# A four-layer graph network: reordering the queues at the seam into its last stage

## The edit

The SyncE queue issues the store of the row tile 2m-2 (m = 31) after the first loads of the last stage instead of ahead of them. In the first four steps (n < 4) and from n = T on, ScalarE's copy of the transposed attention (`turned3`) and the high half (`agg_hi3`) of layer 2 come sooner, ahead of the relu of the hidden half and partly of the norm. On VectorE, the reciprocal (`after_exp`) of tile 0 and the low half (`agg_lo`) of layer 2 come sooner, and the splits of two weight matrices, a natural transpose and the diagonals of layer 3 move: `weights_lo(2)` ahead of step 2, `weights_lo(3)` from the end of step 3 to the end of step 4, the diagonals to behind `h1_lo`. The computation is the same.

```diff
--- before.py
+++ after.py
@@ -1140,7 +1140,7 @@
                         store_halves(2 * p - 2, 0)
                     if fresh(p + 2):
                         load_dots(2 * p + 5)
-                    if pair(p - 1):
+                    if pair(p - 1) and not (isinstance(p, int) and p == PAIRS - 1):
                         store_natural(2 * p - 2, 0)
 
                 run(sp, step, first=0)
@@ -1191,6 +1191,7 @@
                 sp.wait_ge(att_stored, 4 * 32)
                 load_split(0, 0)
                 load_natural(0, 0)
+                store_natural(2 * m - 2, 0)
                 sp.wait_ge(agg_done, 4 * PAIRS)
                 sp.dma_start(gamma_row[:], gamma.partition_broadcast(P)).then_inc(rows_loaded, 16)
                 sp.wait_ge(terms_ready, NV * (T - EARLY))
@@ -1622,20 +1623,29 @@
                     if live(n, 6):
                         ge(act, res_stored, 16 * (n - 6))
                         normalise3(g3.norm, n - 6, g3.z[:], res[:], g3.x_ready)
+                    sparse = isinstance(n, int) and (n < 4 or n >= T)
                     if live(n, 2):
                         prob3(g2, n - 2)
-                    if live(n, -2):
+                    if sparse and live(n, 2):
+                        turned3(g2, n - 2)
+                    if isinstance(n, int) and n == 2:
+                        agg_hi3(g2, n - 2)
+                    if live(n, -2) and not sparse:
                         h1_relu(n + 2, r + 2)
                     if live(n, 1):
                         ge(act, g2.z_ready, n - 4)
                         normalise3(n_1, n - 1, z1[:], x2[(r - 1) % R][:], x2_ready)
-                    if live(n, 2):
+                    if sparse and live(n, 2) and n != 2:
+                        agg_hi3(g2, n - 2)
+                    if live(n, -2) and sparse:
+                        h1_relu(n + 2, r + 2)
+                    if live(n, 2) and not sparse:
                         turned3(g2, n - 2)
                     if live(n, -2):
                         h1_hi(n + 2, r + 2)
                     if live(n, 4):
                         g3.att.act_exp(nc, act, n - 4)
-                    if live(n, 2):
+                    if live(n, 2) and not sparse:
                         agg_hi3(g2, n - 2)
                     if live(n, 4):
                         prob3(g3, n - 4)
@@ -1941,16 +1951,15 @@
                         peak(g2, n - 2)
                     if live(n, 5):
                         agg_lo(g3, n - 5)
-                    if live(n, 1):
+                    if isinstance(n, int) and n == 2:
+                        after_exp(g2, n - 2)
                         second_norm(n - 1)
-                    if live(n, 2):
+                        agg_lo(g2, n - 2)
+                        natural(T - 2, 0)
+                    elif live(n, 1):
+                        second_norm(n - 1)
+                    if live(n, 2) and not (isinstance(n, int) and n == 2):
                         after_exp(g2, n - 2)
-                    if isinstance(n, int) and n == 2:
-                        weights_lo(2)
-                        natural(T - 2, 0)
-                        for s in range(2):
-                            dve.wait_ge(g2.v_spread, s + 1)
-                        diagonals(g3, 3)
                     if live(n, 4):
                         scores(g3, n - 4)
                         leaky(g3, n - 4)
@@ -1959,11 +1968,17 @@
                         residual(g2, n - 3, x2[(r - 3) % R][:])
                         stats(g2, n - 3)
                         g2.norm.dve_mean(nc, dve, n - 3, g2.x_ready)
+                    if isinstance(n, int) and n != 2 and (n < 4 or n >= T) and live(n, 2):
+                        agg_lo(g2, n - 2)
                     if live(n, -2):
                         h1_lo(n + 2, r + 2)
+                    if isinstance(n, int) and n == 2:
+                        for s in range(2):
+                            dve.wait_ge(g2.v_spread, s + 1)
+                        diagonals(g3, 3)
                     if live(n, 4):
                         after_exp(g3, n - 4)
-                    if live(n, 2):
+                    if live(n, 2) and not (isinstance(n, int) and (n < 4 or n >= T)):
                         agg_lo(g2, n - 2)
                     if live(n, 5):
                         residual(g3, n - 5, x3[(r - 5) % R][:])
@@ -1973,6 +1988,7 @@
                         out_elu(T - 1)
                     if isinstance(n, int) and n == 3:
                         natural(T - 1, 1)
+                    if isinstance(n, int) and n == 4:
                         weights_lo(3)
 
                 m = PAIRS - 1
@@ -2000,6 +2016,7 @@
                 second_norm(0)
                 h1_lo(3, 3)
                 first_norm(1, 1)
+                weights_lo(2)
                 run3(dve, step3)
 
             @block.tensor
```

## What the kernel has to compute

```python
# layer 0: adjacency aggregation and a linear map
x = _layernorm(x + _L0_gnn_ref(x, adj, L0_gnn_W, L0_gnn_b), axis=-1)
# layer 1: 4-head attention, elu, one-head attention W_out, elu, then a feed-forward part
#   out = elu(_gat_heads(h, adj, W_out, a_out))
#   y = relu(out @ w1 + b1) @ w2 + b2 + out ; y = layernorm(y) * ln_gamma + ln_beta
x = _layernorm(x + _L1_gnn_ref(x, adj, ...), axis=-1)
# layers 2 and 3: single-head attention on x @ W, slope 0.2
#   logits = leaky(e_src + e_dst), masked; attn = softmax; out = attn @ (x @ W)
x = _layernorm(x + _L2_gnn_ref(x, adj, ...), axis=-1)
x = _layernorm(x + _L3_gnn_ref(x, adj, ...), axis=-1)
```

## Baseline

| | |
|---|---|
| Time, median of 3 runs | 3121.06 us (3119.86 to 3123.91) |
| Time of the profiled execution | 3124.28 us |
| Span of the profiled execution | 3122.6 us |
| TensorE busy (matmul) | 3046.7 us, 98% |
| VectorE busy | 2335.3 us, 75% |
| ScalarE busy | 1728.5 us, 55% |
| GpSimd busy | 2020.5 us, 65% |
| TensorE on the chain that ended last | 74% of the span |

### Its profile

The page is one execution under the profiler, slowest core; times in us unless marked ns, Lnnn a source line. Parts: engine busy times, 40 slices in busy tenths (PEclk is TensorE's granted clock), DMA queues, the critical chain, the costliest instruction groups (busy, mean ns, idle before and its releaser), DMA issues.

```text
span 3122.6 us, 65130 instructions
## 1 busy us (share of the span) xinstructions
PE 3046.7 (98%) x19337; PEld 2667.7 (85%) x19337; DVE 2335.3 (75%) x4889; ACT 1728.5 (55%) x4261; POOL 2020.5 (65%) x2773
## 2 busy tenths in 40 slices
PE   8999989999999999999999999999799999999997
PEld 6888878888888888888898888888688888888885
DVE  6777656777777777777777777775688888888886
ACT  3333335555555555555555555553467676776675
POOL 5666635565665656666565666651488888888886
PEclk9999999999999999999999999999899999999999
DMA  5555411112111111211111111112533323332320
GB/s 189 187 180 180 153 55 33 49 45 56 34 54 47 50 51 44 50 40 54 47 47 54 44 46 45 54 44 61 170 91 101 93 91 94 101 101 91 101 75 31
DMA packets 307718, 244.48 MB, mean 78 GB/s; under 512 B 149952, under 2 KB 215488, under 8 KB 307648
## 3 DMA queue, kind: packets, MB, share of 16 engines
q1 hardware_dynamic: 295872, 218.47, 23.9%
q10 hardware_dynamic: 9216, 16.78, 1.4%
q0 software_dynamic: 2560, 8.39, 0.8%
HBM read 159.68 MB, written 83.89 MB: 78 GB/s over the span
## 4 chain that ended last, share of the span: by engine, by line
PE 74%; issue 6%; POOL 4%; DVE 1%; ACT 1%; SPq 0%; DMA 0%; POOLq 0%; ACTq 0%; DVEq 0%
PE wop L2046 23%; PE hp L2032 19%; PE wop L47 10%; PE hp L2190 5%; PE hp L47 5%; PE agg L2015 4%; PE shared L2054 2%; PE shared L2157 2%; PE agg L2157 2%; POOL w_first L1236 1%; PE shared L248 1%; POOL g_terms L1304 1%; PE smallp L200 1%; POOL cols L389 0%; PE smallp L148 0%
## 5 line engine op out<-in xcount | busy, mean ns | idle before, releaser
L1236 POOL TENSOR_TENSOR w_first<-xd,v_row 128x512 f32<-128x512 f32 x480 | 678.4, 1425 | 401.9 <-DMA xd<-x_scratch 298.5
L2032 PE MATMUL hp<-yT_hi,big_hi 128*128 128x256 f32 x2048 | 594.4, 290 | 0.0
L2032 PE MATMUL hp<-yT_hi,big_lo 128*128 128x256 f32 x2048 | 579.3, 283 | 0.0
L2032 PE MATMUL hp<-yT_lo,big_hi 128*128 128x256 f32 x2048 | 579.0, 283 | 0.0
L2046 PE MATMUL wop<-big_hi,hT_hi 128*128 128x512 f32 x1024 | 424.4, 414 | 0.4 <-ACT v_row L1420 0.4
L1721 DVE TENSOR_TENSOR hT_lo<-ex,hT_hi 128x512 fp32r<-128x512 f32 x256 | 250.8, 980 | 209.6 <-ACT hT_hi L1395 209.6
L2046 PE MATMUL wop<-big_hi,hT_lo 128*128 128x512 f32 x1024 | 401.8, 392 | 0.0
L2046 PE MATMUL wop<-big_lo,hT_hi 128*128 128x512 f32 x1024 | 400.1, 391 | 0.0
L2032 PEld LDWEIGHTS hp<-yT_hi,big_hi 128*128 128x128 f32 x2048 | 392.1, 191 | 7.6 <-DVE yT_lo L1704 0.7
L2032 PEld LDWEIGHTS hp<-yT_lo,big_hi 128*128 128x128 f32 x2048 | 392.1, 191 | 3.1 <-issue 0.2
L2032 PEld LDWEIGHTS hp<-yT_hi,big_lo 128*128 128x128 f32 x2048 | 392.2, 191 | 0.0
(11 more groups left out here) (217 smaller groups left out, 7995.3 us busy)
## 6 DMA issues: line engine op xcount, KB each, us to landing
x0f<-in_x_turned SPq DMA_DIRECT2D x64, 256.0 KB, 2.7
xt<-in_x SPq DMA_DIRECT2D x64, 256.0 KB, 2.9
x_scratch<-w_first ACTq DMA_DIRECT2D x64, 256.0 KB, 2.3
xa<-x_scratch SPq DMA_DIRECT2D x64, 256.0 KB, 2.7
att_hi_scratch<-att_hi SPq DMA_DIRECT2D x64, 256.0 KB, 2.0
att_lo_scratch<-who SPq DMA_DIRECT2D x64, 256.0 KB, 2.0
att_hi<-att_hi_scratch SPq DMA_DIRECT2D x64, 256.0 KB, 3.6
att_lo<-att_lo_scratch SPq DMA_DIRECT2D x64, 256.0 KB, 4.3
```

The lines of the kernel that those rows point to most:

```text
L1236: nc.gpsimd.tensor_tensor(terms[:, k % TR, :], xd[:], v_row[:, k, :], ALU.mult).then_inc(terms_ready, 1)
L2032: ins = nc.tensor.matmul(hp[half][:, s * 2 * P:(s + 1) * 2 * P], a, b, start=c == 0 and i == 0, stop=c == KC - 1 and i == 2)
```

## On the chip

The edit hardly moved the run time (-0.17%).

| | Before | With the change |
|---|---|---|
| Time, median of 22 runs each | 3123.76 us (3119.86 to 3126.52) | 3117.63 us (3115.34 to 3121.83) |
| Ratio to before, 95% interval | | 0.9983 (0.9977 to 0.9988) |
| Time of the profiled execution | 3124.28 us | 3116.35 us |
| Span of the profiled execution | 3122.6 us | 3114.5 us |

The kernel is faster by 0.17%, 3.7 to 7.2 us by the interval; the medians differ by 6.1 us. The prediction had counted 10.3 us from 3121.06 us; with more runs the median of before is 3123.76 us. A gain within 0.2% had been given a chance of 0.19.

A forecast was written before the change was run, and what follows sets the result against it. TensorE has no idle time in the steady parts, so only about 2181 to 2270 us and the last steps can gain. 3.3 + 3.0 + 2.5 + 1.5 + 0.5 = 10.8 us, rounded down: 3110.8 us, range 3104.5 to 3117.5.

The forecast's parts named there:

- the early orders of step 2: Step 2, VectorE: work ahead of the low half moves behind it, low half about 7 us sooner; 3.0 us gain kept.
- the early orders in the last steps: Last steps of the kernel: the change can act there too, for a gain of 0.5 us.
- The store behind the loads: Loads after 2179 us: first wait of 5.9 us disappears, second load moves forward by less; about 3.3 us gain.
- The last weight split: The 4.38 us weight split on VectorE moves out of the way of the following step; 2.5 us gain.
- Slow clock: TensorE's granted clock, 0.88 and 0.83 in two 20 us windows: less slow clock gives about 1.5 us.
- The strongest way to the other side: Step 3: ScalarE's turned copy waits for TensorE's transpose, delaying relu and row tile 4 us; kernel 3128 us; slower: 0.05.

## Afterwards

### Why the prediction was right on the direction and wrong on the size

The forecast was 10.3 us faster (10.8 us by its sum); 6.1 us were measured (3123.76 to 3117.63 us, ratio 0.9983, interval 0.9977 to 0.9988). The time lies 0.13 us above the range. The base alone could explain that: the forecast started from 3121.06 us, a median of three runs, and 22 runs gave 3123.76 us. The real miss is the size of the gain. It was expected in two stretches, the seam (about 108 us, from the last products of layer 1's attention to step 5 of the last stage) and the last steps. Two steps of the prediction failed: the early orders of step 2, given 3.0 us, brought 0.4 us (not clear of zero), and the early orders in the last steps, given 0.5 us of gain, cost 2.3 us.

The main cause of the gain is the move of one weight split, `weights_lo(3)`, from the end of step 3 to the end of step 4 of VectorE's list. Alone it took the kernel from 3123.08 to 3118.07 us (ratio 0.9986, interval 0.9977 to 0.9995); the whole change without it took 3124.00 us beside 3121.72 us (1.0007, 0.9998 to 1.0016), no gain. That the rest brought nothing there fits its parts: moving the row store behind the loads gains alone (0.9991) about what the new order at the end loses (1.0010). At the old place it ran for 4.38 us directly ahead of the residual sum `y` of the next tile and of that step's scores, and TensorE waited 1.41 us for the bank that `y` frees and 1.81 us for the probabilities. At the new place both waits are gone. TensorE needs the split weights only in step 5.

Term by term:

- **The store behind the loads, 3.3 us forecast: right in mechanism and about in size.** Alone it gained 2.8 us (ratio 0.9991, interval 0.9982 to 1.0000, so up to nothing). In the trace of the whole change the first load went out 7.0 us earlier and its wait of 5.9 us vanished, but the second load went out only 3.6 us earlier, and the wait for it grew from 1.8 to 5.2 us. The prediction had sized this step by the second load, on the chain of waits, and not by the 5.9 us, and that was right.
- **The orders of step 2, 3.0 us forecast: wrong.** All early orders of steps 2 and 3 without the last weight split gave 3122.70 us beside 3123.08 us (ratio 1.0001, 0.9992 to 1.0010). The prediction had the low half of layer 2 come 7 us sooner, because all that VectorE ran ahead of it would move behind it. With these orders alone it came 3.1 us sooner, and TensorE's wait for it fell from 2.9 to 1.4 us. The waits for the turned copy and the probabilities fell by 2.2 us more, but 1.2 us came back at the loads and 0.6 us at GpSimd's diagonals, so the seam's idle time fell by only 1.9 us. One item had been misread: the weight split of step 2 does not move behind the low half but to a place ahead of step 2, directly in front of this step's scores. There it took 5.04 us instead of 2.50 us, the scores began 2.8 us after their last input was ready, and TensorE waited 2.40 us for the probabilities made from them. It is the same fault that the move of the other split cures. No run moves this split alone, so what it costs in time stays open; and why not even the 1.9 us of idle time show in the time is known only from one trace, where the low clock rose from 15.7 to 22.4 us.
- **The last weight split, 2.5 us forecast: right mechanism, size probably too small.** It measured 5.0 us alone, with an interval from 1.6 to 7.2 us that holds the forecast. Three more pairs of kernels differ by this move alone, each known to about 4 us (an estimate from the two intervals): 2.5 us on top of the store (0.9983 and 0.9991), 3.1 us on top of the other orders of the first steps (0.9991 and 1.0001), and 7.5 us within the whole change (0.9983 and 1.0007). The two waits that it removes sum to 3.2 us, and idle time fell by 3.7 us. The rest may be clock: over 11 executions with this move alone the granted clock averaged 0.9939, beside 0.9928 over 27 of the kernel before. By estimate these 0.0011 of the time are worth up to 3.4 us, less where TensorE was idle at the low clock anyway.
- **Slow clock, 1.5 us forecast: not shown by the traces, and possible by the averages.** TensorE was busy at 1.2 GHz for 15.7 us of the seam before and for 9.7 us with the change; but with the same instructions in the seam and the old order at the end it was 19.3 us. Between these last two traces the seam differs by 3.8 us (99.4 and 103.2 us) with identical lists. So a single pair of traces can neither prove nor price this term. Averages over many executions say more: the granted clock of the whole change is 0.9932 over its 22 runs, that of the kernel before 0.9925, 0.9928 and 0.9930 in its three other groups of 21 to 33 runs. By estimate that is at most 0.6 to 2.2 us of the gain, over different chips; without the move of the last weight split the clock of the whole change was 0.9917 beside 0.9930, by the same estimate a loss of up to 4 us. By the Trainium skill, page "TensorE: Matmul & The Clock Gate", section "What's actually happening", the clock's monitor runs free of the kernel, and the same kernel counts a different number of slow matmuls at its start from run to run; the 9.7 and 19.3 us, though far from the start, agree with that.
- **The last steps, 0.5 us of gain forecast: the sign was wrong.** The new order at the end alone made the kernel 2.3 us slower (3125.67 beside 3123.37 us, ratio 1.0010, 1.0001 to 1.0019). This step is 2.8 us off, about as far as the orders of step 2, and the only one with the wrong sign. Within the whole change, undoing it gave 0.9980 instead of 0.9983, 0.9 us and within the noise.

ScalarE's timeline in step T shows why, first before and then with the change. `g_own` is the attention of layers 2 and 3, L1558 and L1559 are the high half of layer 2, L337 the exponential of layer 3:

```profile
3078.21 0.42 ACT L352 COPY g_own<-agg 64x64 f32<-64x64 f32 x2
3078.65 0.35 ACT L337 ACTIVATE g_own<-g_own,cols 128x64 f32<-128x64 f32 x1
...
3079.88 0.59 ACT L1558 CAST g_agg_hi<-agg 128x512 fp32r<-128x512 f32 x1 [0.78 <-PE agg L2157]
3080.36 0.40 ACT L1579 ACTIVATE g_own<-g_own,cols 128x128 f32<-128x128 f32 x1
```

```profile
3064.74 0.44 ACT L352 COPY g_own<-agg 64x64 f32<-64x64 f32 x2 [0.47 <-PE agg L343]
3065.20 0.81 ACT L1574 ACTIVATE x<-z,cols 128x512 f32<-128x512 f32 x1
3066.95 0.58 ACT L1559 CAST g_agg_hi<-agg 128x512 fp32r<-128x512 f32 x1 [0.94 <-PE agg L2174]
3067.43 0.35 ACT L337 ACTIVATE g_own<-g_own,cols 128x64 f32<-128x64 f32 x1
...
3068.61 0.40 ACT L1580 ACTIVATE g_own<-g_own,cols 128x128 f32<-128x128 f32 x1 [0.74 <-DVE cols L1914]
```

Before, the exponential followed the copy at once and ran while TensorE aggregated; now ScalarE sits 0.94 us in front of the high half, which waits for that aggregation, and only then starts the exponential. VectorE's reciprocal, which stands behind the low half, follows later still. TensorE's transpose of the layer 3 probabilities pays, before and with the change:

```profile
3080.82 0.33 PE L343 MATMUL smallp<-ident,g_own 128*128 128x128 f32 x1 [0.98 <-ACT g_own L1579]
```

```profile
3069.07 0.33 PE L343 MATMUL smallp<-ident,g_own 128*128 128x128 f32 x1 [2.15 <-ACT g_own L1580]
```

This happens in two steps, 2.3 us together. With only the turned copy kept early there the waits were 1.0 us again, so the early halves cause them. In the profile of the whole change the end also held 13.2 us at the low clock, against 3.4 us before; the order at the end alone showed 11.8 us, but one kernel with the old order at the end had 9.4 us too. The average speaks for a share of the clock in the loss: with the order at the end alone it was 0.9915 over 11 executions, beside 0.9925 over 33 of the kernel before, by estimate at most 3.1 us. The 2.3 us measured are not divided between the two.

Multiplied, the four parts measured alone (0.9991 for the store, 0.9986 for the last weight split, 1.0001 for the orders of steps 2 and 3, 1.0010 for the end) give 0.9988, at the edge of the interval of the whole change; without the end they give 0.9978, and 0.9980 was measured. In pairs the parts brought less than their product: store and last weight split 0.9983 (product 0.9977), orders and last weight split 0.9991 (product 0.9987), both within the noise. The strongest way to the other side, a turned copy that holds up step 3 by 4 us, did not come about as a clear loss: the orders of steps 2 and 3 alone measured 1.0001, though with the last weight split they had 0.9991 where the split alone had 0.9986.

### What to carry to other kernels

Look in each step for work on an in-order engine that nobody needs for another step, and that stands ahead of something another engine waits for within the step: here four subtractions, moved by one step, were worth 5.0 us alone, more than all the rearranged critical copies. When such filler is moved, look at what it then stands in front of: the other split went to just such a place. An early place helps only if its input is there: an instruction that has to wait for TensorE blocks everything behind it, and at the end of a pipeline, where no filler work remains, that wait is paid: two waits of 1.0 us became 2.15 us each. When one wait is removed, size the gain by the next one in line (the second load, the next row tile), and take a size of a few us from timed runs and not from a pair of traces.

### What the runs showed of the hardware

The four subtractions of the last weight split took 4.38 us, while the same four of an earlier weight took 2.48 us. Both inputs of such a subtraction lie in the core's on-chip memory, neither in the accumulator that TensorE writes. The windows around the two in the kernel before, with busy times of TensorE, weight load, VectorE, ScalarE and GpSimd, and then the durations of the four in the second window (shortest, median and longest in ns):

```profile
2198.90:2201.50 2.60, 2.60 (x24) 2.60 (x24) 2.50 (x5) 1.63 (x4) 0.00 (x0) 1.00 0.69 104
2250.00:2254.40 4.40, 3.73 (x29) 3.50 (x27) 4.39 (x5) 2.16 (x5) 3.24 (x3) 1.00 0.00 0
```

```profile
L1852 DVE TENSOR_TENSOR w_lo<-w_second,w_hi x4: 679/1074/1780, 2250.0 to 2253.7; 128x512 fp32r<-128x512 f32 x4
```

With GpSimd idle one subtraction took about 0.68 us; with GpSimd busy for 3.24 of 4.40 us, mostly in elementwise products of the same shape, the longest took 1.78 us. A subtraction of the same shape that reads one input from that accumulator did not lengthen: here are 55 of them between 2300 and 3050 us, where GpSimd was busy for 635.84 of 750 us.

```profile
L1865 DVE TENSOR_TENSOR g_agg_lo<-agg,g_agg_hi x55: 690/692/692, 2305.7 to 3041.5; 128x512 fp32r<-128x512 f32 x55
```

The Trainium skill, page "GPSIMD Engine Reference", section "1. Specifications", says that GpSimd shares its memory interfaces with VectorE and that VectorE's instructions with two inputs in that memory contend with it; these rows agree. The new place of the last split did not escape it (4.77 us), so the gain came from what the split stood in front of and not from its own length.

Second, the low clock of TensorE differs between single executions by more than most terms of this change. Two traces with the same lists at the seam held 9.7 and 19.3 us of it there, and two others, the kernel before and the one with the new order at the end alone, 15.7 and 23.8 us; about half of that is time lost.
